# ScalarE's plane sums moved ahead of its f stores, the third group product moved behind a whole f pair, and the pixel product moved between two f halves

## The chip, the cores and the metric

The kernel runs on one core of a Trainium2 chip. Its engines are TensorE (PE, matrix products; PEld is its weight load), VectorE (DVE), ScalarE (ACT), GpSimd (POOL) and SyncE (SP, which issues most of the DMAs). Each engine runs its own instruction list in order and waits on semaphores for the others. The metric is the device time of one execution in microseconds, the median of several runs.

## The reference

For 16 images of 256 channels and 32 x 32 pixels:

```python
x = x + conv(groupnorm(x))      # L0
x = x + attention(groupnorm(x)) # L1
# L0, with cw 64x256 and the normalised x:
f = relu(einsum('nchw,oc->nohw', x, cw) + conv_b)            # 64 channels
g = relu(einsum('nc,oc->no', x.mean((2, 3)), cw) + conv_b)   # one value per image and channel
# 5x5 and dilated 3x3 depthwise kernels are computed per image and channel from g
# and from its mean over all 16 images; both are applied to f, biases added, then
out = einsum('nchw,oc->nohw', concat([y1, y2]), fuse_w) + fuse_b
```

Every image's depthwise kernels need the mean of g over all images, so nothing behind the taps can be finished before the statistics of the last image are known. In L1 the mask hides every real pixel: query blocks at the border attend to padding alone, and the inner blocks, all of whose keys are hidden alike, get the mean of their window. So the kernel needs only sums over windows of x, one 256 x 256 matrix, and an addition to the inner 16 x 16 pixels.

## The kernel before, in words

Each engine's list is written out by hand, and waits are on counted semaphores. Work falls into a head and a loop over 16 images.

**Head.** All of x (16 images, two planes of 128 channels by 1024 pixels each) is loaded once by SP into `xs`. The statistics go in four batches of four images. A batch k takes this path: ScalarE makes the mean and mean square of 4 or 3 planes (`x_sums(k, u)`, lines 410 to 423: one Copy and one Square per plane, each with an accumulated sum), VectorE those of the other planes (`x_stats`, line 560); VectorE gathers them (`group_sums`, line 577, which waits for all of ScalarE's sums of the batch) and signals `s_gin`; TensorE averages over groups (`groups(k)`, line 786); VectorE forms the variance (lines 585 to 589), GpSimd the power -1/2 (line 303), VectorE the pixel means and shifts (`scale`, lines 594 and 595, semaphore `s_gmr`), GpSimd the scaled weights `wsc` (line 313).

The product f is made for pairs of images: `f_pair(q)` for q = 0 to 4 (line 803: 8 matmuls, two recorded instructions each) and, for the last three pairs, six half pairs `f_half(i)` (line 841: 4 matmuls). Pair q needs the weights of batch q // 2. ScalarE adds the bias, applies relu and stores the result (`store_f(q)`, lines 435 and 436, semaphore `s_fev`; `store_half`, lines 448 and 449, semaphore `s_hev`). `f_pair(q)` for q of 3 or more waits for `store_f(q - 3)`, and `f_half(0)` for `store_f(2)`, since they share PSUM banks. `shifts(k)` (line 792) is a small product that gives the bias of f.

SP writes each stored f to DRAM (`write_f`, tensor `fd`) and reads it back three times, shifted (`copies(n)`, tensor `fc`).

Behind `groups(3)` come the pixel product (line 860, from `spread`, which waits for the fourth `s_gmr`), VectorE's scales for the taps (lines 648 to 655), the product that spreads them over the partitions (line 865, `sel`), `f_half(2)`, the first taps (lines 666 to 677 on VectorE, line 515 on ScalarE), and then the loop.

**Loop.** For image n TensorE applies the taps (line 886: 64 small matmuls), VectorE transposes the image twice (`transpose_image`, line 700, and `order_image`, line 710), TensorE fuses the channels of the image before (line 902), VectorE adds to x (line 715) and sums blocks (line 724). Image 0's and 1's `order_image` wait until the written f of images 2 to 5 has landed, since they share an SBUF region (`reg`). The tail adds the attention's values to the inner pixels and stores them.

Of the kernel before, what the change touches and what calls it, by code (L numbers as in the profile page):

```python
# [15 lines left out]
NC2 = C // 128  # L16
# [52 lines left out]
def build(nc, x, cw_t, columns, wkv, wout_t, out):  # L69
    with ExitStack() as ctx:  # L70
# [93 lines left out]
        s_wsc, s_pbias = sem("scaled_weights_ready"), sem("shift_product_done")  # L164
# [243 lines left out]
        def _(act):  # L408
# [3 lines left out]
            def x_sums(k, u):  # L412
                j, c = ACT_UNITS[k][u]
                n = k * BATCH + j
                act.wait_ge(s_x[n], 16)
                if k >= 2 and u == 0:
                    act.wait_ge(s_gout, k - 1)
                for e, (func, scale, dst) in enumerate(((ACT.Copy, 1.0 / HW, mv[:, n, c, 0:1]),
                                                        (ACT.Square, HW ** -0.5, gin[k % 2][:, j, c, 1:2]))):
                    m = XS_BEFORE[k] + 2 * u + e  # L420
                    if m >= 2:
                        act.wait_ge(s_xs, m - 1)
                    act.activation(junkl[m % 2], plane(n, c), func, scale=scale, accum_out=dst).then_inc(s_xs, 1)  # L423

            def store_f(q, cols=(0, 1)):
                k, p = q // 2, q % 2
                act.wait_ge(s_fmm, q + 1)
                act.wait_ge(s_fbias, 2 * (k + 1))
                if q == 0:
                    act.wait_ge(s_zero, 2)  # L430
                bias = fbias[:, 2 * (k % 2) + p:2 * (k % 2) + p + 1]
                src = fbank[q][:, :].rearrange("p (a b u s) -> p b s a u", b=4, u=16, s=2)
                dst = slots[q].rearrange("p (h s k w) -> p h s k w", h=4, s=2, w=PITCH)
                for col in cols:
                    act.activation(dst[:, 2:4, col, 0:8, 1:17], src[:, 0:2, col], ACT.Relu, bias=bias)
                    ins = act.activation(dst[:, 0:2, col, 1:9, 1:17], src[:, 2:4, col], ACT.Relu, bias=bias)
                if cols[-1]:
                    ins.then_inc(s_fev, 1)

            def store_half(i):  # L440
                q, h = LATE[i]
# [53 lines left out]
                x_sums(0, u)  # L495
            for u in range(3):
                x_sums(1, u)
            store_f(0)
            x_sums(2, 0)
            store_f(1)  # L500
            x_sums(2, 1)
            x_sums(2, 2)
            x_sums(3, 0)
            x_sums(3, 1)
            store_f(2, (0,))
            x_sums(3, 2)
            x_sums(3, 3)
            store_f(2, (1,))
            store_f(3)
            store_f(4)  # L510
            store_half(0)
# [264 lines left out]
        def _(pe):  # L776
# [18 lines left out]
            def f_pair(q, halves=(0, 1)):  # L795
                k, p = q // 2, q % 2
                pe.wait_ge(s_wsc, k + 1)
                if q >= 3:
                    pe.wait_ge(s_fev, q - 2)
                for h in halves:  # L800
                    for c in range(NC2):
                        for m, parts in enumerate((LO, HI)):
                            mm = pe.matmul(fbank[q][parts, h * HALF:(h + 1) * HALF], wsc[k % 2][:, c, 2 * p + m, :],  # L803
                                           plane(2 * q + m, c)[:, h * HALF:(h + 1) * HALF],
                                           start=(c == 0), stop=(c == NC2 - 1))
                if halves[-1]:
                    mm.then_inc(s_fmm, 1)
# [5 lines left out]
            f_pair(0, (1,))  # L813
            f_pair(1)
            shifts(1)
            f_pair(2, (0,))
            groups(2)
            f_pair(2, (1,))
            f_pair(3)
            shifts(2)  # L820
            f_pair(4)
            groups(3)

            def f_half(i, cs=(0, 1)):
                q, h = LATE[i]
                if cs[0] == 0:
                    pe.wait_ge(s_wsc, q // 2 + 1)
                    if i == 0:
                        pe.wait_ge(s_fev, 3)
                    elif i == 1:  # L830
                        pe.wait_ge(s_fbias, 6)
                    elif i == 2:
                        pe.wait_ge(s_fev, 4)
                    elif i == 3:
                        pe.wait_ge(s_hev, 2)
                    else:
                        pe.wait_ge(s_hev, i)
                        pe.wait_ge(s_at, 1)
                for c in cs:
                    for m, parts in enumerate((LO, HI)):  # L840
                        mm = pe.matmul(late_bank[i][parts, :], wsc[q // 2 % 2][:, c, 2 * (q % 2) + m, :],  # L841
                                       plane(2 * q + m, c)[:, h * HALF:(h + 1) * HALF],
                                       start=(c == 0), stop=(c == NC2 - 1))
                if cs[-1]:
                    mm.then_inc(s_hmm, 1)

            def attention_matrix():
                pe.wait_ge(s_attw, 32)
# [5 lines left out]
                mm.then_inc(s_atm, 1)  # L854

            f_half(0)
            f_half(1, (0,))
            pe.wait_ge(s_gmr, BATCHES)
            for c in range(NC2):
                mm = pe.matmul(px[:, 64:64 + N + BATCH], cw[:, c, :], spread[:, c, :], start=(c == 0), stop=(c == NC2 - 1))  # L860
            mm.then_inc(s_gmm, 1)
            f_half(1, (1,))
            flat = reg[0:64, 4696:5208]
            pe.wait_ge(s_sx, 2)
            pe.matmul(px[0:KROWS, 0:64], sel, flat[:, 0:64], start=True, stop=True).then_inc(s_smm, 1)
# [154 lines left out]
```

## Time and profile before

| | us |
|---|---|
| median of 3 runs | 183.85 (182.86 to 184.98) |
| the profiled execution | 183.04 |
| its span, first to last instruction | 181.1 |
| TensorE busy | 138.3 (76%) |
| VectorE busy | 141.9 (78%) |
| ScalarE busy | 109.2 (60%) |
| GpSimd busy | 93.1 (51%) |

The span is 1.94 us shorter than the time of its execution. Busy shares are averages over head, loop and tail, which have different limits; times within the span count from its start. The head reaches to 59.79 us, where the first taps begin on TensorE.

### The profile page before, as it was taken

Reading aid. Unit: us, or ns where it says so; the run is one execution under the profiler, and the core shown is the slowest. Engines: PE = TensorE matmul, PEld = TensorE weight load, DVE = VectorE, ACT = ScalarE, POOL = GpSimd, SP = SyncE. Lnnn points to the kernel's source line nnn. Section 1 sums busy time; section 2 is a strip of 40 time slices with the busy share of each in tenths; the row PEclk is TensorE's granted clock in tenths of the full one; section 3 lists DMA queues with packets and bytes.
Section 4 is the critical chain, followed back from the end, with each engine's and each line's share of the span. In section 5 each row is a group of like instructions: output and inputs, shape, how many; then the busy total and the mean of one; then the engine's idle time right before and its main releaser. Section 6 shows DMA issues by size and latency. Waiting matters only on the chain.

```text
span 181.1 us, 5835 instructions
## 1 busy us (share of the span) xinstructions
PE 138.3 (76%) x2396; PEld 75.2 (42%) x2396; DVE 141.9 (78%) x277; ACT 109.2 (60%) x224; POOL 93.1 (51%) x139
## 2 busy tenths in 40 slices
PE   0020178919999999999999779869999999997340
PEld 0020132303333556565466364534675466743330
DVE  0079898868726959679989978997999999999830
ACT  2478391999975671944955652752855586545620
POOL 8900363605023586135233859631799935587460
PEclk9999999996999999999999999999999999999955
DMA  4999999999589999999998989898579999686956
GB/s 151 409 410 409 411 409 408 412 410 397 146 265 246 290 255 271 247 290 271 281 283 267 292 288 293 301 297 274 171 259 351 374 371 383 213 310 227 356 211 232
DMA packets 29418, 54.97 MB, mean 303 GB/s; under 512 B 2384, under 2 KB 19536, under 8 KB 27856
## 3 DMA queue, kind: packets, MB, share of 16 engines
q1 hardware_dynamic: 28976, 54.14, 89.4%
q10 hardware_dynamic: 416, 0.46, 0.7%
q8 instruction: 19, 0.31, 0.7%
q14 instruction: 7, 0.06, 0.1%
HBM read 32.80 MB, written 21.79 MB: 301 GB/s over the span
## 4 chain that ended last, share of the span: by engine, by line
PE 37%; DVE 18%; issue 10%; ACT 2%; POOL 1%; DVEq 0%
PE pf L902 17%; PE pt L886 11%; DVE reg L710 5%; DVE reg L700 5%; DVE xs L715 4%; PE pt L841 3%; DVE bs L724 2%; PE px L927 1%; PE pf L841 1%; PE pt L852 1%; ACT junks L481 1%; POOL cw L402 1%; PE pf L936 1%; ACT junks L478 0%; DVE xs L192 0%
## 5 line engine op out<-in xcount | busy, mean ns | idle before, releaser
L902 PE MATMUL pf<-reg,cst 128*128 128x512 f32 x128 | 59.4, 606 | 2.4 <-issue 1.3
L481 ACT ACTIVATE junks<-xs,sm 128x1024 bf16<-128x1024 f32 x31 | 35.5, 1148 | 21.9 <-DVE xs L715 21.7
L715 DVE SCALAR_TENSOR_TENSOR xs<-pf,cst,xs 128x1024 f32<-128x1024 f32 x31 | 38.4, 1265 | 2.8 <-PE pf L902 2.7
L902 PEld LDWEIGHTS pf<-reg,cst 128*128 128x128 f32 x128 | 22.9, 189 | 30.0 <-issue 29.7
L423 ACT ACTIVATE wa<-xs 128x1024 bf16<-128x1024 f32 x28 | 29.3, 1066 | 9.2 <-DMA xs<-x_dram 9.2
L334 POOL TENSOR_TENSOR pre<-cst,sv 128x512 f32<-128x512 f32 x15 | 15.9, 1062 | 19.7 <-ACT reg L458 10.5
L192 POOL TENSOR_TENSOR xs<-xs,sm 128x128 f32<-128x128 f32 x58 | 21.4, 403 | 8.3 <-ACT sm L465 8.3
L700 DVE STREAM_TRANSPOSE reg<-pt 128x1024 f32<-128x1024 f32 x16 | 19.9, 1243 | 6.2 <-PE pt L886 5.9
L560 DVE BATCH_NORM_STATS2 sm<-xs 128x6 f32<-128x512 f32 x36 | 22.5, 682 | 0.3
L724 DVE TENSOR_REDUCE bs<-xs 128x9 f32<-128x576 f32 x32 | 22.5, 746 | 0.0
L303 POOL TENSOR_TENSOR sm<-sm 128x8 f32<-128x8 f32 x4 | 6.6, 1639 | 27.8 <-DVE sm L587 27.8
L710 DVE STREAM_TRANSPOSE reg<-reg 128x1024 f32<-128x1024 f32 x16 | 19.9, 1245 | 0.5
L337 POOL TENSOR_TENSOR pre<-pre,sm 128x512 f32<-128x512 f32 x15 | 19.6, 1310 | 1.2
L886 PE MATMUL pt<-fc,reg 64*32 64x128 f32 x1024 | 16.9, 271 | 2.6 <-issue 2.6
L886 PE MATMUL pt<-fc,wa 64*32 64x128 f32 x1024 | 17.0, 271 | 0.7 <-issue 0.6
L886 PEld LDWEIGHTS pt<-fc,reg 64*32 64x32 f32 x1024 | 14.2, 105 | 7.0 <-issue 6.2
L803 PE MATMUL pf<-xs,junkt 128*64 128x512 f32 x64 | 16.7, 666 | 0.2 <-POOL junkt L313 0.2
L886 PEld LDWEIGHTS pt<-fc,wa 64*32 64x32 f32 x1024 | 14.3, 105 | 4.8 <-issue 4.0
L458 ACT ACTIVATE reg<-pre,cst 128x512 f32<-128x512 f32 x16 | 11.2, 757 | 1.0 <-POOL pre L337 1.0
L786 PE MATMUL px<-sm,cst 128*128 128x16 f32 x8 | 1.8, 301 | 13.0 <-DVE sm L577 13.0
L458 ACT ACTIVATE wa<-pre,cst 128x512 f32<-128x512 f32 x14 | 9.8, 751 | 0.4 <-POOL pre L337 0.4
L841 PE MATMUL pt<-xs,junkt 128*64 128x512 f32 x40 | 9.7, 605 | 0.0
(110 smaller groups left out, 143.7 us busy)
## 6 DMA issues: line engine op xcount, KB each, us to landing
xs<-x_dram SPq DMA_DIRECT2D x15, 1024.0 KB, 18.9
fc<-fd SPq DMA_DIRECT2D x48, 306.0 KB, 4.7
out_dram<-xs SPq DMA_DIRECT2D x32, 256.0 KB, 4.7
out_dram<-xs SPq DMA_DIRECT2D x16, 512.0 KB, 3.6
fd<-own SPq DMA_DIRECT2D x20, 153.0 KB, 5.5
fd<-reg SPq DMA_DIRECT2D x12, 153.0 KB, 6.9
xs<-x_dram SPq DMA_DIRECT2D x2, 512.0 KB, 17.3
cst<-columns_dram ACTq DMA_DIRECT2D x1, 319.0 KB, 5.1
```

The source lines that it names most:

```text
L192: ins = engine.tensor_tensor(rows, rows, add.to_broadcast([128, 8, 2, 8]), ALU.add)
L337: pool.tensor_tensor(flat, flat, dk.unsqueeze(1).to_broadcast([KROWS, GROUPS, WCOL]), ALU.add).then_inc(s_pre, 1)
L423: act.activation(junkl[m % 2], plane(n, c), func, scale=scale, accum_out=dst).then_inc(s_xs, 1)
L458: ins = act.activation(wchannel(n, c), taps_of(n), ACT.Relu, scale=mask2[:, c:c + 1])
L481: act.activation(junk[m % 2], plane(n, c), ACT.Square, bias=nwb[:, c:c + 1], accum_out=accq[:, 1, m:m + 1]).then_inc(s_sq, 1)
L560: ins = dve.bn_stats(bst[:, j, c, h, :], plane(n, c)[:, h * HALF:(h + 1) * HALF])
L700: dve.transpose(yt.rearrange("p (q k s m) -> p s k q m", q=8, k=4, s=8), pt12[:, :]).then_inc(s_t1, 1)
L710: dve.transpose(dst, yt).then_inc(s_y2, 1)
L715: dve.scalar_tensor_tensor(out=plane(n, c), in0=pf[c][:, :], scalar=fb[:, c:c + 1], in1=plane(n, c), op0=ALU.add, op1=ALU.add, accum_out=r ...
L724: dve.reduce_sum(bs[:, 9 * (m % 16):9 * (m % 16) + 9].rearrange("p (a b) -> p a b", a=3), src, AX.XY).then_inc(s_bs, 1)
L886: mm = pe.matmul(pt[t][32 * j:32 * j + 32, 128 * s:128 * s + 128], wgroup(n, t, g, r), rhs, start=(r == 0), stop=(r == 1), tile_position=( ...
L902: mm = pe.matmul(pf[c][:, h * HALF:(h + 1) * HALF], fw[:, 128 * c:128 * (c + 1)], y2[n % 2][:, h * HALF:(h + 1) * HALF], start=True, stop= ...
```

## The change

Four things move; nothing is added to or taken from the computation.

- On ScalarE `x_sums(2, 0)` goes ahead of `store_f(0)`, `x_sums(2, 1)` and `x_sums(2, 2)` ahead of `store_f(1)`, and all of `x_sums(3, ...)` ahead of `store_f(2)`, which had been cut in two around the last two of them.
- On TensorE `f_pair(2)` is no longer cut in two around `groups(2)`: the whole pair stands ahead of it.
- On TensorE the pixel product (line 860 before) stood in the middle of `f_half(1)`; now it stands between `f_half(0)` and the whole of `f_half(1)`.
- The parameters that made the cuts are gone, which shifts line numbers by 1 to 8.

```diff
-            def store_f(q, cols=(0, 1)):
+            def store_f(q):
...
+            x_sums(2, 0)
             store_f(0)
-            x_sums(2, 0)
-            store_f(1)
             x_sums(2, 1)
             x_sums(2, 2)
-            x_sums(3, 0)
-            x_sums(3, 1)
-            store_f(2, (0,))
-            x_sums(3, 2)
-            x_sums(3, 3)
-            store_f(2, (1,))
+            store_f(1)
+            for u in range(4):
+                x_sums(3, u)
+            store_f(2)
             store_f(3)
...
             shifts(1)
-            f_pair(2, (0,))
+            f_pair(2)
             groups(2)
-            f_pair(2, (1,))
             f_pair(3)
...
             f_half(0)
-            f_half(1, (0,))
             pe.wait_ge(s_gmr, BATCHES)
             for c in range(NC2):
                 mm = pe.matmul(px[:, 64:64 + N + BATCH], cw[:, c, :], spread[:, c, :], start=(c == 0), stop=(c == NC2 - 1))
             mm.then_inc(s_gmm, 1)
-            f_half(1, (1,))
+            f_half(1)
```

ScalarE's list from its first plane sums to `store_f(1)` (rows of line 423 are plane sums, two per plane; 435 and 436 the stores, `pf` the bank they read):

```order
-L423 ACTIVATE wa,sm<-xs 128x1024 x14
+L423 ACTIVATE wa,sm<-xs 128x1024 x16
 L435 ACTIVATE reg<-pf,sm 128x2x8x16
 L436 ACTIVATE reg<-pf,sm 128x2x8x16
 L435 ACTIVATE reg<-pf,sm 128x2x8x16
 L436 ACTIVATE reg<-pf,sm 128x2x8x16
-L423 ACTIVATE wa,sm<-xs 128x1024 x2
+L423 ACTIVATE wa,sm<-xs 128x1024 x4
 L435 ACTIVATE reg<-pf,sm 128x2x8x16
 L436 ACTIVATE reg<-pf,sm 128x2x8x16
```

Eight planes' sums now stand ahead of the first store where seven stood, and two between the first two stores where one stood; so the tenth plane, the last of batch 2, has its sums ahead of `store_f(1)`.

TensorE's list before, from `shifts(1)` to `f_half(2)` (792 is a shift product, 803 an f pair or half of one, 786 a group product, 841 an f half, 860 the pixel product, 865 the spreading one):

```order
L792 MATMUL pt0<-sm,cw 128x4 x2
L803 MATMUL pt12<-xs,junkt 64x512 x4
L786 MATMUL px<-sm,cst 128x16
L803 MATMUL pt12<-xs,junkt 64x512 x4
L803 MATMUL pf0<-xs,junkt 64x512 x8
...
L841 MATMUL pt12<-xs,junkt 64x512 x4
L841 MATMUL pt0<-xs,junkt 64x512 x2
L860 MATMUL px<-sm,cw 128x20 x2
L841 MATMUL pt0<-xs,junkt 64x512 x2
L865 MATMUL px<-reg,cst 128x64
```

The same stretch of TensorE's list now:

```order
L788 MATMUL pt0<-sm,cw 128x4 x2
L799 MATMUL pt12<-xs,junkt 64x512 x8
L782 MATMUL px<-sm,cst 128x16
L799 MATMUL pf0<-xs,junkt 64x512 x8
...
L835 MATMUL pt12<-xs,junkt 64x512 x4
L852 MATMUL px<-sm,cw 128x20 x2
L835 MATMUL pt0<-xs,junkt 64x512 x4
L857 MATMUL px<-reg,cst 128x64
```

Four matmuls of `f_pair(2)` have gone from behind the third group product to ahead of it, and two of `f_half(1)` from ahead of the pixel product to behind it.

## Rows read from the trace of the kernel before

**Rows 1.** Chain that ended last, head: start us, us, engine, tile, line.

```profile
55.53 0.64 PE px L860 x4
57.39 0.43 PE px L865 x2
57.82 1.87 PE pf L841 x8
59.79 2.02 PE pt L886 x127
64.63 1.97 PE pt L886 x127
```

**Rows 2.** Timeline of TensorE: start us, us, instructions, [idle before and its releaser].

```profile
28.94 0.40 PE L786 MATMUL px<-sm,cst 128*128 128x16 f32 x2 [0.74 <-DVE sm L577]
29.26 5.37 PE L803 MATMUL pf<-xs,junkt 128*64 128x512 f32 x24
...
35.10 1.94 PE L803 MATMUL pt<-xs,junkt 128*64 128x512 f32 x8
40.82 0.40 PE L786 MATMUL px<-sm,cst 128*128 128x16 f32 x2 [3.78 <-DVE sm L577]
41.14 3.24 PE L803 MATMUL pt<-xs,junkt 128*64 128x512 f32 x8
44.17 4.04 PE L803 MATMUL pf<-xs,junkt 128*64 128x512 f32 x16
...
48.68 3.65 PE L803 MATMUL pf<-xs,junkt 128*64 128x512 f32 x16
52.26 0.40 PE L786 MATMUL px<-sm,cst 128*128 128x16 f32 x2
```

**Rows 3.** Timeline of VectorE, same columns.

```profile
40.59 0.17 DVE L577 COPY sm<-sm 128x8 f32<-128x8 f32 x1 [1.48 <-ACT wa L423]
...
49.60 0.17 DVE L577 COPY sm<-sm 128x8 f32<-128x8 f32 x1 [0.79 <-ACT wa L423]
...
67.93 1.25 DVE L710 STREAM_TRANSPOSE reg<-reg 128x1024 f32<-128x1024 f32 x1
```

**Rows 4.** Timeline of ScalarE, same columns.

```profile
22.64 1.06 ACT L423 ACTIVATE wa<-xs 128x1024 bf16<-128x1024 f32 x1 [2.93 <-DMA xs<-x_dram]
...
25.19 1.06 ACT L423 ACTIVATE wa<-xs 128x1024 bf16<-128x1024 f32 x1 [0.36 <-DMA xs<-x_dram]
...
31.25 0.48 ACT L435 ACTIVATE reg<-pf,sm 128x256 f32<-128x256 f32 x1 [3.87 <-PE pf L803]
...
34.77 0.49 ACT L435 ACTIVATE reg<-pf,sm 128x256 f32<-128x256 f32 x1
...
36.19 1.10 ACT L423 ACTIVATE wa<-xs 128x1024 bf16<-128x1024 f32 x1
...
48.33 1.08 ACT L423 ACTIVATE wa<-xs 128x1024 bf16<-128x1024 f32 x1
```

**Rows 5.** Stretches: busy time of each engine, PEclk the granted clock, DMA share, GB/s.

```profile
28.30:37.00 8.70, 8.06 (x38) 2.94 (x38) 7.25 (x25) 5.75 (x13) 4.77 (x3) 1.00 1.02 409
...
40.80:44.20 3.40, 3.38 (x12) 1.24 (x14) 2.61 (x10) 3.40 (x7) 1.68 (x2) 0.62 1.02 406
```

**Rows 6.** Timeline of SP: start of the issue, us that issuing took, line.

```profile
48.42 1.78 SPq L232 DMA_DIRECT2D fc<-fd  x3
...
53.34 2.11 SPq L232 DMA_DIRECT2D fc<-fd  x3
...
56.63 2.48 SPq L224 DMA_DIRECT2D fd<-reg  x4
```

**Rows 7.** Timeline of GpSimd.

```profile
44.16 1.05 POOL L313 TENSOR_TENSOR junkt<-cw,sm 128x512 f32<-128x512 f32 x1 [0.62 <-POOL sm L303]
```

**Rows 8.** Tile fc, reads issued by SP from 53 to 55.6 us.

```profile
DMA to landing us min/median/max: 4.7/5.0/5.4
```

**Rows 9.** Tile fd, writes issued by SP from 56.6 to 59.2 us.

```profile
DMA to landing us min/median/max: 5.8/6.9/7.4
```

More of the change, by code:

```diff
@@ L433, in store_f @@
                 dst = slots[q].rearrange("p (h s k w) -> p h s k w", h=4, s=2, w=PITCH)
-                for col in cols:
+                for col in range(2):
                     act.activation(dst[:, 2:4, col, 0:8, 1:17], src[:, 0:2, col], ACT.Relu, bias=bias)
                     ins = act.activation(dst[:, 0:2, col, 1:9, 1:17], src[:, 2:4, col], ACT.Relu, bias=bias)
-                if cols[-1]:
-                    ins.then_inc(s_fev, 1)
+                ins.then_inc(s_fev, 1)
             def store_half(i):
@@ L822, in _, with f_half @@
             groups(3)
-            def f_half(i, cs=(0, 1)):
+            def f_half(i):
                 q, h = LATE[i]
[L826 to L839, printed above, removed]
+                pe.wait_ge(s_wsc, q // 2 + 1)
+                if i == 0:
+                    pe.wait_ge(s_fev, 3)
+                elif i == 1:
+                    pe.wait_ge(s_fbias, 6)
+                elif i == 2:
+                    pe.wait_ge(s_fev, 4)
+                elif i == 3:
+                    pe.wait_ge(s_hev, 2)
+                else:
+                    pe.wait_ge(s_hev, i)
+                    pe.wait_ge(s_at, 1)
+                for c in range(NC2):
                     for m, parts in enumerate((LO, HI)):
@@ L843, in f_half @@
                                        start=(c == 0), stop=(c == NC2 - 1))
-                if cs[-1]:
-                    mm.then_inc(s_hmm, 1)
+                mm.then_inc(s_hmm, 1)
             def attention_matrix():
```

## The prediction

> **What bounds the kernel now.** I read the chain that ended last first, then the timelines of TensorE, VectorE and ScalarE in the head. The chain [rows 1] begins at the pixel product at 55.53, goes through the spreading product at 57.39 and `f_half(2)`, and enters the first taps at 59.79. From there it stays on TensorE and later VectorE, image after image. So whatever starts the first taps earlier starts all 16 images earlier, and the head is worth reading for what delays 59.79.
>
> The view of the chain begins too late to say why the pixel product is at 55.53. It waits for the fourth `s_gmr`, which follows the fourth group product. TensorE's timeline [rows 2] has that product at 52.26 with no idle time ahead of it, while VectorE signalled its input at 49.60 [rows 3]: it stood 2.5 us in TensorE's list behind `f_pair(4)`. So TensorE's own backlog set 52.26. The backlog starts at 37.04, where TensorE had done the first half of `f_pair(2)` and waited 3.78 us for the third group product at 40.82 [rows 2]. Behind that wait stood the other half of `f_pair(2)`, whose weights had long been there. The group product waited for VectorE's line 577, and that for ScalarE's sums: VectorE was ready at 40.59 - 1.48 = 39.11 [rows 3]. ScalarE spent the time on `store_f(1)`, from 34.77 to 36.19 [rows 4], while two planes of batch 2 were still to be summed.
>
> The wait has a second price. In 40.8 to 44.2 the granted clock was 0.62, after 1.00 in 28.3 to 37 [rows 5], and the half pair behind the wait took 3.24 us where the first half took 1.94; `f_pair(3)` then took 4.04 where `f_pair(4)` took 3.65 [rows 2]. The levels are 2.4 GHz (1.00) and 1.2 GHz, and the stretch holds both.
>
> **The plane sums of batch 2.** I rebuild ScalarE's timeline. Images land evenly: image 6 was taken up, after a wait for its load, at 22.64 and image 7 at 25.19 [rows 4], so 2.55 us apart. By that image 8 lands at 27.74, 10 at 32.84, 11 at 35.39, 12 at 37.9, 14 at 43.0, the last plane of 15 at 45.6. A store takes 36.19 - 34.77 = 1.42 us, and a plane's sums (34.77 - 31.25) - 1.42 = 2.10 [rows 4].
>
> - `x_sums(2, 0)`: 27.74 to 29.84. It fits into the 3.87 us in which ScalarE waited for `f_pair(0)`, so it costs nothing, and `store_f(0)` stays at 31.25 to 32.67.
> - `x_sums(2, 1)`: 32.84 to 34.94; `x_sums(2, 2)`: waits for image 11, 35.39 to 37.49.
> - VectorE is ready at 39.11, later than that. So line 577 comes at 39.11 and no longer at 40.59: **1.48 us** earlier, with VectorE's own statistics as the new last.
>
> `store_f(1)` moves from 34.77 to 37.49, and ends 2.7 us later at 38.9. Who waits for it: `f_pair(4)` (below, 43.8 at the earliest) and `write_f(2)`, `write_f(3)`. SP reaches those two only behind the issue of `copies(0)`, 48.42 + 1.78 = 50.2 [rows 6]. Both are later, so nothing is lost.
>
> **The third group product behind the whole `f_pair(2)`.** The pair starts at 35.10 and takes 3.65 as `f_pair(4)` did, to 38.75. The group product can start at 40.82 - 1.48 = 39.34, so the extra half is hidden in what was idle time, with 0.6 us to spare (that end is a modelled one). If ScalarE's gain were not there, it would still be hidden, now by the 3.78 us wait. TensorE then idles 0.6 us instead of 3.78. After the 0.74 us idle at 28.94 the next 12 matmuls ran at full pace, 5.37 us or 0.45 each [rows 2], at 1.00 [rows 5]; so I take the clock to stay up.
>
> From the group product on: 0.32, `f_pair(3)` 3.65 to 43.3, `shifts(2)` about 0.5, `f_pair(4)`. The latter's weights came in 44.16 + 1.05 - 40.82 = 4.39 us behind the group product [rows 2, 7]; that makes 43.73 here, at about the time that TensorE is there. `f_pair(4)` from 43.85 to 47.5. Before, it ended at 52.3: TensorE alone could run the fourth group product 4.8 us earlier.
>
> **The plane sums of batch 3.** Now the input of that product is last. ScalarE: `store_f(1)` to 38.9, then four planes at 2.1 us each, with images 12 and 14 landed by then: to 47.3. VectorE needs the last plane (45.6), two half-plane statistics and the gathering, also to about 47.7. Line 577 goes from 49.60 to about 47.8 and the group product to about 48.05: **4.2 us** earlier than 52.26. Some 3 us of this come from the refilled wait and the clock, the rest from sums that no longer stand around stores.
>
> **What follows the fourth group product.** `f_half(0)` waits for `store_f(2)`, now behind all sums: 47.3 + 1.42 = 48.7. It runs to 50.7, beside VectorE's and GpSimd's part of the path from group product to pixel product, which took 55.53 - 52.26 = 3.27 us [rows 1, 2]. So the pixel product starts at 48.05 + 3.27 = 51.3, TensorE idle for 0.6 ahead of it. ScalarE then has `store_f(2)`, `store_f(3)`, `store_f(4)` in a row, to 51.6, and `store_half(0)`, to about 52.7, in time for the taps.
>
> **The pixel product ahead of the whole of `f_half(1)`.** Before, two of this half's matmuls filled the wait and two ran behind, and the spreading product came 57.39 - 55.53 = 1.86 us behind the pixel product. Its VectorE path takes 1.8 of that. Now four matmuls run behind: 0.55 for the product itself and 1.94 make 2.5, so TensorE is last there and the spreading product comes at 53.8: **0.6 us** lost. From it to the taps I keep 59.79 - 57.39 = 2.40 us. First taps at 56.2, against 59.79.
>
> **The sum.** 4.2 - 0.6 = 3.6 us. Bounds for the two rebuilt terms: the fourth group product lies between 47.5 (TensorE alone, +0.5) and 48.9 (sums and loads a microsecond later than by even landing), and the half's price between 0 and 0.7. That gives 2.6 to 4.7.
>
> **Does the loop take it?** Its waits hang on the first taps except for DMAs that SP started by its own order. `copies(0)` is issued by 50.2; with the longest landing of `copies(1)`, 5.4 us [rows 8], it is there by 55.6, ahead of 56.2. `copies(1)` is issued by 53.34 + 2.11 = 55.45 [rows 6] and lands by 60.9; the second taps would be due at 64.63 - 3.6 = 61.0 [rows 1]. `write_f(5)` is issued by 56.63 + 2.48 = 59.1 and lands after 5.8 to 7.4 us [rows 6, 9], at 64.9 to 66.5; the second `order_image` would be due at 67.93 - 3.6 = 64.3 [rows 3]. It may slip by up to 2.2 us. I take this as absorbed, since TensorE fuses image 1 only some 8 us behind it, after more taps and an f half, but it is the weakest place.
>
> **Rivals.** (1) *The written f comes too late.* `order_image(1)` slips up to 2.2 us, VectorE's adds behind it too, and the loop keeps the slip. Against it: VectorE waits for TensorE in the first images. For it: no DMA of this stretch starts earlier than before, since SP is held by the loads and its own issuing. Gain 3.6 - 2.2 = 1.4 to 3, so 180.5 to 182.4.
>
> (2) *The clock falls nevertheless*, which would make it slower. The place is `f_pair(3)` to `f_half(2)`: in the new order TensorE pauses at about 38.8, 47.5, 48.4 and 50.7. Each half pair at the low clock costs 3.24 - 1.94 = 1.3 us [rows 2]. `f_pair(3)` and `f_pair(4)` hold four half pairs, 5.2 us, which would put the fourth group product at 52.7, later than before; with `f_half(1)` and `f_half(2)` slow as well, 2.6 more, and the lost 0.6, the first taps come 3.6 us late: 186.6. It decides against the change from about three slow half pairs on. Against it stands the 0.74 us pause that cost nothing. The Trainium skill, "TensorE: Matmul & The Clock Gate", section "What's actually happening", says that the throttled state is the default and activity releases it. By that rule the pauses are what could bring the low clock back here; the trace agrees with it at 40.8 to 44.2 only behind a pause of 3.78 us, and shows the full clock behind a short one.
>
> (3) *The change does not move what it names*: ScalarE finds images 10 and 11 later than evenly spaced, and line 577 stays near 40.6. The refilled half still saves TensorE its 3.24 us there. With line 577 of batch 3 at 49.6, the fourth group product comes at 49.8, a gain of 2.5 - 0.6 = 1.9: 181.1 to 182.
>
> **How the numbers follow.** The profiled execution took 183.04, of which the span is 181.1; it lies 0.81 under the median. From its own time the sum gives 179.4, from the median 180.25. I take 179.9. Chances: the forecast 0.68, rival 1 0.15, rival 3 0.10, rival 2 0.07. The forecast's own range, with its bounds and half a microsecond for the runs' spread, is 178.3 to 181.3; leaving out rival 2 and the slow ends of the others gives 178.3 to 182.3. About 1% is what a measurement can tell from no change. Faster by more than that is under 182.0: all of the forecast and half of the two lesser gains, 0.80; within 1% 0.13; slower 0.07.
>
> **What would show it.** In the profile of the changed kernel: a Copy and Square of ScalarE between 27.7 and 29.9; line 577 of batch 2 at about 39.1 without a wait for ScalarE; TensorE's group products at 39.3 and 48.0, each behind a short pause; a granted clock of 1.00 throughout 37 to 56; the pixel product at 51.3, the spreading one at 53.8 directly behind `f_half(1)`; the first taps at 56.2. The forecast is wrong if the taps start there and the end is not 3.6 us earlier (rival 1, seen at `order_image(1)`), or if f products of 1.94 us per half become slower.

## Result, and the profile after

| | before | after |
|---|---|---|
| median of 20 runs each, us | 184.96 (182.42 to 187.35) | 183.3 (180.1 to 186.48) |
| ratio after / before | | 0.9891 [0.9846, 0.9937] |
| the profiled execution, us | 183.04 | 184.55 |
| its span, us | 181.1 | 182.8 |

In this measurement the changed kernel is 1.1% faster, 1.7 us by the medians and 2.0 by the ratio, where 3.6 were forecast; 183.3 lies outside the range of 178.3 to 182.3. The same pair of kernels measured twice more gave ratios of 1.0001 and 0.982 (below). The ratios compare the executions within 1.5% of each kernel's fastest, the medians all of them; the profiled execution of after, 184.55, is one of its slower ones. Part of the miss is level: this measurement has the kernel before at 184.96, so the execution from which I summed lies 1.9 us under its median.

TensorE in the head, with the columns of [rows 2]. The lines of the code have moved: 782 was 786, 799 was 803, 835 was 841, 852 was 860, 857 was 865, 878 was 886, 894 (the fuse) was 902.

```profile
34.96 3.65 PE L799 MATMUL pt<-xs,junkt 128*64 128x512 f32 x16
39.23 0.40 PE L782 MATMUL px<-sm,cst 128*128 128x16 f32 x2 [0.62 <-DVE sm L573]
...
44.42 3.65 PE L799 MATMUL pf<-xs,junkt 128*64 128x512 f32 x16 [0.57 <-POOL junkt L313]
48.70 0.40 PE L782 MATMUL px<-sm,cst 128*128 128x16 f32 x2 [0.62 <-DVE sm L573]
49.59 1.94 PE L835 MATMUL pt<-xs,junkt 128*64 128x512 f32 x8 [0.49 <-ACT reg L436]
51.95 0.62 PE L852 MATMUL px<-sm,cw 128*128 128x20 f32 x4 [0.43 <-DVE sm L591]
52.50 1.94 PE L835 MATMUL pt<-xs,junkt 128*64 128x512 f32 x8
54.37 0.43 PE L857 MATMUL px<-reg,cst 64*128 64x64 f32 x2
...
56.77 2.02 PE L878 MATMUL pt<-fc,wa 64*32 64x128 f32 x128
...
61.54 1.31 PE L878 MATMUL pt<-fc,reg 64*32 64x128 f32 x73
64.78 1.08 PE L878 MATMUL pt<-fc,reg 64*32 64x128 f32 x55 [1.93 <-issue]
65.80 3.70 PE L894 MATMUL pf<-reg,cst 128*128 128x512 f32 x8
```

Down to the first taps this is the forecast with small shifts: 56.77, against 59.79 in [rows 2], a lead of 3.02 us. Then image 1's taps are cut in two: after 73 records TensorE stands still for 1.93 us with nothing to wait for but "issue". Before, these taps and the first fuse read

```profile
64.56 2.04 PE L886 MATMUL pt<-fc,reg 64*32 64x128 f32 x128
66.53 3.70 PE L902 MATMUL pf<-reg,cst 128*128 128x512 f32 x8
```

so at the fuse 0.73 of the 3.02 us is left, and image 2's taps start at 71.2 instead of 71.9. The chain that ended last runs through the same pause (start, us, what):

```profile
61.61 1.24 PE pt L878 x73
62.85 1.93 issue
64.78 1.08 PE pt L878 x55
65.86 3.63 PE pf L894 x8
```

The granted clock no longer falls in the head. These stretches of after, with the columns of [rows 5], have 1.00 where [rows 5] has 0.62 from 40.8 to 44.2:

```profile
37.00:40.80 3.80, 3.18 (x16) 1.07 (x14) 2.63 (x13) 3.80 (x11) 0.48 (x1) 1.00 1.02 406
40.80:44.20 3.40, 3.02 (x16) 1.09 (x12) 2.86 (x7) 3.40 (x7) 2.04 (x2) 1.00 1.03 412
...
123.00:130.00 7.00, 7.00 (x138) 3.94 (x137) 5.46 (x7) 1.67 (x6) 1.04 (x2) 0.76 0.68 219
```

The last of them is where this one execution falls behind that of before. Later in the loop of after:

```profile
114.39 0.65 PE L878 MATMUL pt<-fc,wa 64*32 64x128 f32 x26 [0.60 <-issue]
...
122.00 0.84 PE L878 MATMUL pt<-fc,reg 64*32 64x128 f32 x35 [1.83 <-issue]
122.77 5.40 PE L894 MATMUL pf<-reg,cst 128*128 128x512 f32 x8
...
141.28 2.03 PE L878 MATMUL pt<-fc,wa 64*32 64x128 f32 x128 [1.00 <-DMA fc<-fd]
```

And in the loop of before:

```profile
108.73 0.48 PE L886 MATMUL pt<-fc,reg 64*32 64x128 f32 x17 [1.03 <-issue]
...
115.10 0.65 PE L886 MATMUL pt<-fc,wa 64*32 64x128 f32 x26 [0.60 <-issue]
...
122.43 0.84 PE L886 MATMUL pt<-fc,reg 64*32 64x128 f32 x35 [1.55 <-issue]
123.21 3.70 PE L902 MATMUL pf<-reg,cst 128*128 128x512 f32 x8
```

The kernel before has such pauses too, at the same records, but later in the loop. Up to the fuse at 122.77 the changed kernel leads by 0.44 us. There a fuse takes 5.40 us instead of 3.70, at a clock of 0.76, and at 141.28 the copies are late by 1.00: it ends 1.7 us behind.

**What the pauses are.** Counting TensorE's records from the start (products, weight loads and the few semaphore records between them), every pause inside a group of taps in before and after stands, to within one record, behind record 449 or a multiple of 256 after it; the one at 64.78 is behind record 705. The trace has a DMA queue of its own named "instruction". For the whole execution of before, and for 0.2 us of after (packets, MB, share of 16 engines' time):

```profile
q8 instruction: 19, 0.31, 0.7%
```

```profile
q8 instruction: 1, 0.02, 47.5%
```

So 19 transfers of 16 KB run during the execution, and TensorE's 4846 records make 18.9 blocks of 256. The second row is from 61.7 to 61.9 us of after; from 61.0 to 61.7 there is none. By its packet's times this transfer goes from 61.80 to 63.32, and TensorE goes on at 64.78, 1.46 us behind the landing.

I set these transfers beside the records for the 16 blocks behind record 449, in before, after and 14 runs below. The transfer of a block starts 0.3 to 5.9 us behind TensorE's entry into the block before it (in 255 of 256 cases), and takes 0.9 to 2.2 us. It is not shown that the entry is what asks for it: the first transfer, which brings the block behind record 449 while the head still runs, started between 4.2 us ahead of the entry into the block before (pixel_alone) and 11 us behind it (quiet). Where TensorE had to pause, it went on 1.25 to 1.65 us behind the landing (all but one of some 60 pauses over 0.5 us). So a pause is the delay of the start, plus the transfer, plus some 1.4 us, less the time that TensorE needs for one block. For the block behind record 705: before enters at 60.92, the transfer starts 1.87 later, lands at 63.96, and TensorE comes to record 706 1.59 us behind that, with little to spare. After enters at 57.91, 3.0 us earlier, but the transfer starts 3.89 later. **Two of the three microseconds are this delay.** The Trainium skill, "Trainium Architecture — The Big Picture", section "The software stack", has instructions of 64 bytes, by which 16 KB would hold an estimated 256 of them: the trace agrees with that count. It also has the streams put into each engine's instruction memory when the kernel is loaded; here the measurement decides, as blocks are still moved during the execution.

**Theories for the experiments.** A: TensorE waits for its own instructions, whose transfer starts late because other DMA traffic holds it up. B: the attention weights, whose loads SP issues just then (55.04 to 56.14 in after), are the traffic that decides. C: the pause is chance, and the gain is as large as the head's lead in most executions. (The expectations say theory I or T for A, rival S for its opposite, and theory II for C.)

### The profile page after: what moved, and what is told of

It is laid out like the page before. It is cut to its first block, busy times and chain, and to the rows that moved or that the text cites. A ratio compares the mean times of both kernels' runs of the same rounds, so it can differ in the third digit from the quotient of the medians.

```text
span 182.8 us, 5834 instructions
## 1 busy us (share of the span) xinstructions
PE 138.9 (76%) x2396; PEld 75.7 (41%) x2396; DVE 142.3 (78%) x277; ACT 109.3 (60%) x224; POOL 93.1 (51%) x139
## 4 chain that ended last, share of the span: by engine, by line
PE 42%; DVE 10%; issue 9%; DMA 4%; POOL 3%; ACT 2%; SPq 1%; DVEq 0%; POOLq 0%
PE pf L894 20%; PE pt L878 13%; PE pt L835 4%; DMA fc<-fd 4%; DVE reg L706 3%; DVE reg L696 3%; DVE xs L711 2%; PE px L919 1%; PE pf L835 1%; DVE bs L720 1%; PE pt L845 1%; POOL cw L368 1%; POOL xs L192 1%; ACT junks L480 1%; SPq L232 1%
## 5 line engine op out<-in xcount | busy, mean ns | idle before, releaser
L894 PE MATMUL pf<-reg,cst 128*128 128x512 f32 x128 | 61.1, 620 | 1.9 <-issue 1.2
L894 PEld LDWEIGHTS pf<-reg,cst 128*128 128x128 f32 x128 | 23.5, 194 | 30.6 <-issue 30.4
L878 PE MATMUL pt<-fc,reg 64*32 64x128 f32 x1024 | 17.5, 272 | 4.7 <-issue 4.7
L799 PE MATMUL pf<-xs,junkt 128*64 128x512 f32 x64 | 16.2, 653 | 0.7 <-POOL junkt L313 0.7
## 6 DMA issues: line engine op xcount, KB each, us to landing
xs<-x_dram SPq DMA_DIRECT2D x15, 1024.0 KB, 18.9
```

The lines of the kernel that those rows point to most:

```text
L878: mm = pe.matmul(pt[t][32 * j:32 * j + 32, 128 * s:128 * s + 128], wgroup(n, t, g, r), rhs, start=(r == 0), stop=(r == 1), tile_position=( ...
L894: mm = pe.matmul(pf[c][:, h * HALF:(h + 1) * HALF], fw[:, 128 * c:128 * (c + 1)], y2[n % 2][:, h * HALF:(h + 1) * HALF], start=True, stop= ...
```

## Experiments

Ratios are against runs of the kernel before on the same chip. From each profile the table gives, in us, the first taps; when TensorE enters the block behind record 449; how long behind that the transfer of the next block starts; when it lands; the pause at that block's end (behind 705); the first fuse; and the span. Then the medians of the timed runs, with that of before, and the ratio.

| kernel | taps | enters | delay | lands | pause | fuse | span | medians | ratio |
|---|---|---|---|---|---|---|---|---|---|
| before | 59.79 | 60.92 | 1.87 | 63.96 | none | 66.53 | 181.1 | | |
| after | 56.77 | 57.91 | 3.89 | 63.32 | 1.93 | 65.80 | 182.8 | 183.3 / 184.96 | 0.9891 [0.9846, 0.9937] |
| after_again | 57.30 | 58.44 | 3.96 | 63.86 | 1.97 | 66.36 | 183.2 | 184.26 / 184.22 | 1.0001 [0.9936, 1.0066] |
| after_third | 57.79 | 60.44 | 1.58 | 63.16 | none | 66.04 | 180.1 | 181.94 / 184.48 | 0.982 [0.9746, 0.9894] |
| block_shift | 57.26 | 57.74 | 3.69 | 62.52 | 1.49 | 65.83 | 185.9 | 186.97 / 184.22 | 1.011 [1.0002, 1.0219] |
| weights_early | 57.28 | 58.41 | 2.63 | 62.50 | 0.55 | 64.91 | 180.3 | 182.17 / 184.22 | no interval |
| weights_double | 57.06 | 58.20 | 3.35 | 62.57 | 0.56 | 65.01 | 180.7 | 182.13 / 184.57 | no interval |
| quiet | 58.12 | 61.51 | 1.10 | 63.65 | none | 67.11 | 183.6 | 186.1 / 184.48 | no interval |
| noisy_before | 59.67 | 60.81 | 5.86 | 67.80 | 3.60 | 71.24 | 187.6 | 189.9 / 184.48 | 1.0318 [1.0229, 1.0406] |
| weights_early_before | 61.85 | 62.98 | 0.94 | 64.88 | none | 68.58 | 182.5 | 184.81 / 184.57 | 0.9982 [0.9937, 1.0026] |
| sums_alone | 56.58 | 57.71 | 3.34 | 62.15 | 1.13 | 64.80 | 177.4 | 183.34 / 184.81 | 0.9924 [0.9864, 0.9985] |
| pair_alone | 60.38 | 61.52 | 1.22 | 63.89 | none | 67.12 | 181.2 | 183.48 / 184.81 | 0.9952 [0.989, 1.0014] |
| pixel_alone | 62.51 | 63.65 | 0.70 | 65.49 | none | 69.24 | 183.6 | 186.41 / 184.57 | 0.9907 [0.9829, 0.9984] |
| sums_and_pair | 57.03 | 58.16 | 3.59 | 62.84 | 1.11 | 65.23 | 180.7 | 182.84 / 184.22 | 0.9872 [0.9793, 0.995] |
| weights_early_sums_pair | 57.17 | 58.30 | 1.78 | 61.25 | none | 63.90 | 179.0 | 181.9 / 184.57 | 0.9826 [0.9768, 0.9884] |
| best_again | 56.70 | 57.83 | 3.07 | 62.00 | 0.20 | 64.75 | 177.5 | 181.69 / 184.48 | 0.988 [0.982, 0.994] |

The column of delays sorts itself by the one of entries: nine kernels that enter at 57.7 to 58.5 wait 1.8 to 4.0 us for the transfer's start (all but two over 3.0), six that enter at 60.4 or later 0.7 to 1.9, and noisy_before 5.86.

### Is the pause chance? The changed kernel twice more

No edit.

> The changed kernel once more, for a second trace. Theory I (instruction supply): TensorE's list comes in blocks, and the block that begins inside image 1's taps arrives too late; the pause of about 1.9 us in the middle of these taps is there again at the same instruction (73 records in, within a few), some 1.4 us behind the landing of an instruction transfer, with the first taps again at about 56.8 and the fuse of image 0 at about 65.8. Theory II (chance): the pause was an accident of one execution; the fuse of image 0 then starts at about 63.7 and the time is some 2 us lower than that of the first trace's path. Time against the kernel before: I 0.988 to 0.996, II 0.98 to 0.985.

> The changed kernel a third time, for its ratio and for what a long pause does. Ratio to the kernel before 0.985 to 1.000. If the pause in image 1's taps is again close to 2 us, the granted clock may fall behind it, and the fuse of image 0 then takes about 5.4 us in place of 3.7; if it is under 1.2 us, the fuse takes 3.7.

The first has the same cut at the same record, and this time the slow fuse directly behind it:

```profile
62.07 1.31 PE L878 MATMUL pt<-fc,reg 64*32 64x128 f32 x73
65.35 1.08 PE L878 MATMUL pt<-fc,reg 64*32 64x128 f32 x55 [1.97 <-issue]
66.36 5.40 PE L894 MATMUL pf<-reg,cst 128*128 128x512 f32 x8
```

Its granted clock from 66 to 72 is 0.72; image 2's taps start at 73.4, later than the 71.9 of before, and no gain is measured: 1.0001, where theory I expected 0.988 to 0.996. The other has no pause at record 73 but one at the border 256 records earlier, in image 0's taps:

```profile
60.44 0.89 PE L878 MATMUL pt<-fc,wa 64*32 64x128 f32 x43 [1.15 <-issue]
```

It enters that block at 60.44 then, and the next transfer has a delay of 1.58. So what recurs is a pause at a border, not its place and not its length. The three ratios of the same pair of kernels, 0.9891, 1.0001 and 0.982 (0.985 to 1.000 was expected of the third), lie further apart than their intervals are wide: C falls, since the lead of the head is cut in each of the three profiles, but what is left varies. The fastest of sums_alone's ten executions (below), 179.26, has the pause too, with 1.13 us.

### Where does it cut? 24 more matmuls ahead (block_shift)

```diff
                 mm.then_inc(s_yb, 1)
+            for _ in range(24):
+                pe.matmul(pf[1][:, 0:1], fw[:, 0:128], yb, start=True, stop=True)
```

> The changed kernel with 24 extra one-column products on TensorE in its idle time at 10 us (they add 96 instructions ahead of everything, and write a bank that is overwritten later; the result is not changed by them). Theory I: every block border moves by 96 instructions, 48 records of the taps, towards the start of the list: no pause 73 records into image 1's taps, and one, if any, 25 records in. The late pauses, which stood at 111, 102 and 93 records of three later images, move to about 63, 54 and 45. A rival that ties the pause to what these taps read (the copies of image 1 or a wait): it stays 73 records in. Time: within 0.5% of the changed kernel by either.

```profile
62.02 0.64 PE L880 MATMUL pt<-fc,reg 64*32 64x128 f32 x25
64.15 1.75 PE L880 MATMUL pt<-fc,reg 64*32 64x128 f32 x103 [1.49 <-issue]
```

The cut moved from record 73 to 25, by 48, and 24 matmuls are 48 product records. Nothing else in the program knows of this place. So the pause hangs on the position in TensorE's list, not on a semaphore, a tile or an image. The late pauses were expected 63, 54 and 45 records into three later images and are not there; others are, of 0.45 to 4.03 us, at borders where after has none. By its ratio the kernel is slower than before, and not within 0.5% of the changed kernel as expected; that the other borders cause it is likely but not shown.

### Which traffic delays it? (weights_early, weights_double, quiet, noisy_before)

weights_early moves the two loads of the attention weights from behind `copies(1)` to ahead of `copies(0)`:

```diff
             write_f(1)
+            sp.dma_start(wv..., wkv...).then_inc(s_attw, 16)
+            sp.dma_start(wot..., wout_t...).then_inc(s_attw, 16)
...
             copies(1)
-            sp.dma_start(wv..., wkv...).then_inc(s_attw, 16)
-            sp.dma_start(wot..., wout_t...).then_inc(s_attw, 16)
```

> The changed kernel with the two loads of attention weights (0.5 MB) issued by SyncE ahead of the first copies instead of between the second copies and the writes of f pair 2. Theory I with traffic as what delays the instruction transfer: less is queued on the DMA engines from 55 to 62 us, the transfer that started at 61.8 starts a microsecond or more earlier, the pause in image 1's taps falls from 1.9 us to under 1, and the time falls by 1 to 2 us against the changed kernel. If the transfer's start does not depend on traffic: the pause stays at 1.9 and the time within 0.3%. Theory II: no pause in either.

The pause fell from 1.93 to 0.55 and the fuse came 0.89 us earlier than in after, as B had it. By the medians it is 2.1 us under after_again on the same chip (182.17 and 184.26), but its six times spread from 178.65 to 189.07. The test of B is to load more at the old place. The edit adds 0.25 MB to the 0.5 MB of the weights, half as much again and not the double that the expectation names:

```diff
+            for c in range(NC2):
+                sp.dma_start(at[:, c * C:(c + 1) * C], wkv[C + 128 * c:C + 128 * (c + 1), :]).then_inc(s_attw, 16)
...
-                pe.wait_ge(s_attw, 32)
+                pe.wait_ge(s_attw, 64)
```

> The changed kernel with the attention weights' traffic doubled: 0.25 MB more are read, into a region that is not yet in use, right behind the two loads of weights. Theory I with traffic: the transfer of the instructions for image 1's taps starts later still, and the pause, 1.9 us with one load and 0.55 with none in this stretch, grows to 2.5 to 4 us; the fuse of image 0, at 65.8 to 66.4 in the changed kernel, comes at 66.5 to 68; time 0.3 to 1% above the changed kernel's. If the traffic does not delay the transfer: a pause of 1.9 as before.

The added weights gave 0.56 as well, where 2.5 to 4 us were expected by B and 1.9 otherwise. **B falls**: that traffic alone does not set the pause, and the 0.55 of weights_early can't be credited to its move. quiet thins out the whole stretch, by issuing `write_f(4)`, `write_f(5)` and the weights only behind `copies(2)`:

```diff
-            sp.dma_start(wv..., wkv...).then_inc(s_attw, 16)
-            sp.dma_start(wot..., wout_t...).then_inc(s_attw, 16)
-            write_f(4)
-            write_f(5)
...
+                if n == 0:
+                    write_f(4)
+                    write_f(5)
+                    sp.dma_start(wv..., wkv...).then_inc(s_attw, 16)
+                    sp.dma_start(wot..., wout_t...).then_inc(s_attw, 16)
```

> The changed kernel with the attention weights and the writes of f pair 2 issued behind the third copies, so that SyncE issues nothing from about 55 us to the end of the first taps. Theory T (the transfer of the instructions waits behind the DMAs that are then in flight): it starts by about 60, lands by 61.2, and no pause stands 73 records into image 1's taps, which follow at 61.8 in one piece; the fuse of image 0 at about 64. Rival S (the transfer starts at a time that other DMAs do not set): it starts between 61 and 62.4 as in the other early kernels, and the pause is 0.5 to 2 us. In either case VectorE's second ordering transposition, which needs these writes, waits until about 70, so the whole is not faster than the changed kernel.

```profile
61.51 0.89 PE L879 MATMUL pt<-fc,wa 64*32 64x128 f32 x43 [1.88 <-issue]
```

The pause is 1.88 us at the border ahead. The transfer for it ran from 58.99 to 60.25, late as in after_third (58.04 to 59.53), where nothing was changed, so the pause's place can't be put down to the thinner traffic. TensorE then enters the block at 61.51 and the next transfer is in time, with a delay of 1.10. It started at 62.61, where theory T had it by about 60, and the fuse came at 67.11 instead of 64; the late entry leaves open which theory fits, and A is not confirmed by this run. The other direction is clearer: the kernel before, which had no pause there, with 1 MB more traffic behind `write_f(5)`:

```diff
+        scratch = nc.dram_tensor("scratch", [128, 2 * HW], F32).ap()
...
+            for k in range(2):
+                sp.dma_start(scratch[:, k * HW:(k + 1) * HW], x_v[:, k, :]).then_inc(s_store, 16)
...
-            sp.wait_ge(s_store, 16 * 3 * N)
+            sp.wait_ge(s_store, 16 * (3 * N + 2))
```

> The kernel before with 1 MB copied from DRAM to a scratch tensor in DRAM behind the writes of f pair 2, ahead of the third copies. Theory T: the transfer that started at 62.8, with the first taps at 59.8, starts 1 us or more later in relation to the first taps, and the kernel before gets the pause 73 records into image 1's taps that only the early kernels have shown, 1 to 4 us. Rival S: no pause there. The third copies land later by either, so the time rises by several us.

```profile
64.48 1.31 PE L889 MATMUL pt<-fc,reg 64*32 64x128 f32 x73
69.39 1.93 PE L889 MATMUL pt<-fc,reg 64*32 64x128 f32 x55 [3.60 <-issue]
```

TensorE is no earlier than in before (it enters at 60.81), but the transfer starts 5.86 us behind that instead of 1.87, and the cut is at the same record, 73, with 3.60 us. The other 15 profiles have 0.7 to 4.0 us there, so the added traffic delayed the instructions, as theory T expected, and the pause needs no lead. This rests on one profile, and later in the loop delays of up to 5.9 us stand without added traffic (block_shift).

Does moving the weights do anything by itself? The same move on the kernel before:

> The kernel before with the attention weights loaded ahead of the first copies, nothing else. In the kernel before no pause stands in image 1's taps, so by theory I there is nothing to win: the fuse of image 0 at 66.5 as before and a time within 0.4%. If the earlier load is worth something by itself (its traffic slows the copies or the writes of f): 0.5 to 1% faster than the kernel before.

Nothing measurable, 0.9982. There is no pause at record 73 there to remove. The fuse comes at 68.58 and not at 66.5, since this profile's head is later (taps at 61.85, see the last section).

### The three parts one by one

Each alone on the kernel before. sums_alone has ScalarE's order:

```diff
+            x_sums(2, 0)
             store_f(0)
-            x_sums(2, 0)
-            store_f(1)
             x_sums(2, 1)
             x_sums(2, 2)
+            store_f(1)
...
```

> The kernel before with ScalarE's order alone changed; TensorE's list as before. By the forecast's way of counting the third group product comes 1.5 us earlier, the second half of f pair 2 behind it, and the fourth group product is set by TensorE's backlog, 8 matmuls and two small products later: about 2.7 us earlier than before in relation to the third wait's start. The gap between third and fourth group product, 11.44 us before and 9.47 in the changed kernel, is then about 10.2. If the sums alone bring the whole gain: 9.5.

```profile
39.30 0.40 PE L783 MATMUL px<-sm,cst 128*128 128x16 f32 x2 [2.34 <-DVE sm L574]
39.63 1.94 PE L800 MATMUL pt<-xs,junkt 128*64 128x512 f32 x8
...
49.05 0.40 PE L783 MATMUL px<-sm,cst 128*128 128x16 f32 x2
...
63.79 1.08 PE L883 MATMUL pt<-fc,reg 64*32 64x128 f32 x55 [1.13 <-issue]
```

The fourth group product comes 52.26 - 49.05 = 3.2 us earlier with the sums alone, where 2.7 were expected; the gap from the third is 9.75 us, between the two values expected. The half pair still waits behind the third product, 2.34 us, but takes 1.94 and not 3.24, as the clock is 1.00 from 40.8 to 44.2. The first taps, 56.58, are as early as with all three parts.

pair_alone has the whole pair 2 ahead of the third product:

```diff
-            f_pair(2, (0,))
+            f_pair(2)
             groups(2)
-            f_pair(2, (1,))
```

> The kernel before with f pair 2 whole ahead of the third group product, ScalarE's order as before. The third group product stays behind ScalarE's sums, about 2 us behind the end of the pair; the fourth is set by the sums of batch 3 (line 577), which in the kernel before were ready 2.5 us ahead of TensorE. The gap between third and fourth group product falls from 11.44 us to about 9.0, and the first taps come about 2.4 us earlier than in the kernel before. If TensorE's backlog did not set the fourth group product: no change of the gap.

Its head is one of those with long f pairs (last section), so it is set beside weights_early_before, whose head is the same kind: fourth product at 52.86 against 54.31, 1.45 us. From the third product to the fourth it took 9.73 us, where 9.0 were expected, for the clock still fell, to 0.57 from 44.2 to 48.2.

pixel_alone has the pixel product ahead of the whole of `f_half(1)`:

```diff
-            f_half(1, (0,))
             pe.wait_ge(s_gmr, BATCHES)
...
-            f_half(1, (1,))
+            f_half(1)
```

> The kernel before with the third part of the change alone: the pixel product ahead of the whole of f half 1. By the forecast's term the spreading product comes 2.5 us behind the pixel product where it came 1.86, and the first taps 0.6 us later, at about 60.4; the group products stay where they were (40.8 and 52.3). If VectorE's path hid the two matmuls after all: no delay. Time 0 to 0.5% above the kernel before; less than these runs can tell.

```profile
57.69 0.62 PE L859 MATMUL px<-sm,cw 128*128 128x20 f32 x4 [1.00 <-DVE sm L595]
58.25 1.94 PE L841 MATMUL pt<-xs,junkt 128*64 128x512 f32 x8
60.11 0.43 PE L864 MATMUL px<-reg,cst 64*128 64x64 f32 x2
```

The spreading product comes 2.42 us behind the pixel product; in weights_early_before, the same head, 59.45 - 57.58 = 1.87. This part costs 0.55 us. As a time it is not settled: its ratio says faster and its median (186.41 against 184.57) slower.

sums_and_pair leaves that part out, with the other two as in the changed kernel:

```diff
             f_half(0)
+            f_half(1, (0,))
             pe.wait_ge(s_gmr, BATCHES)
...
-            f_half(1)
+            f_half(1, (1,))
```

> The change without its third part: ScalarE's sums and the whole f pair 2 as changed, the pixel product in the middle of f half 1 as before. By the forecast's sum the first taps start 0.6 us earlier than in the changed kernel (about 56.2). Theory I: the pause in image 1's taps ends with the landing of the instructions, so it grows by what the taps gain, and the time is within 0.3% of the changed kernel. Rival (the pause has a fixed length, or is chance): 0.6 us, 0.3%, faster than the changed kernel.

Spreading at 1.87 behind again, first taps 57.03, and a pause of 1.11: shorter than the 1.93 of after, where theory I had it grow by what the taps gain. So the lead alone does not set its length. The ratio, 0.9872, cannot be told from that of after.

### The version that the runs point to

The sums, the whole pair 2, the pixel product in its old place, and the weights' loads early; run twice.

> The sums and the whole f pair 2 of the change, the pixel product in the middle of f half 1 as before, and the attention weights loaded ahead of the first copies. Theory I: the first taps at about 56.2 to 57, a pause in image 1's taps of under 1 us, the fuse of image 0 at about 64.3 against 66.5 in the kernel before, and some 2 us, 1.1%, off the time before. If the loop gives back whatever the head gains: within 0.5% of the kernel before.

> Once more the version with the change's sums and whole f pair 2, the pixel product in the middle of f half 1, and the attention weights early, to narrow its interval: the ratio to the kernel before lies in 0.977 to 0.990 (0.983 the first time); in the trace a pause of under 1 us in image 1's taps.

```profile
57.17 2.02 PE L882 MATMUL pt<-fc,wa 64*32 64x128 f32 x128
...
61.94 2.03 PE L882 MATMUL pt<-fc,reg 64*32 64x128 f32 x128
63.90 3.70 PE L898 MATMUL pf<-reg,cst 128*128 128x512 f32 x8
```

In the first the transfer starts 1.78 us behind the entry, as in before, and image 1's taps are whole. The first fuse is 2.63 us earlier than in before: the lead of 2.62 at the first taps gets through in full. In best_again the transfer starts 3.07 us behind, and of a lead of 3.09 us 1.78 is left at the first fuse. Medians are 2.7 and 2.8 us under before (0.9826 and 0.988), better than before in both runs. That it is better than the changed kernel is not shown: that one's three ratios run from 0.982 to 1.0001, and on the one chip where both ran the medians are 181.69 and 181.94 (after_third).

## Why the prediction was wrong, point by point

- **ScalarE's sums, and line 577.** Right to 0.1 us at the third product: VectorE's gathering (line 573 now) stood at 39.01, forecast 39.11, and the product at 39.23, forecast 39.34.
- **The whole pair 2 and the clock.** Right as forecast: pause 0.62, pair 3.65, clock 1.00, both pairs behind at 3.65. The share, "some 3 us" of the 4.2 from "the refilled wait and the clock", was wrong for the refilled wait: sums_alone brings 3.2 us without it, some 1.7 of them because the clock stays up (3.24 - 1.94 at the half pair, 4.04 - 3.60 at `f_pair(3)`). There it stayed up behind a wait of 2.34 us, and in pair_alone it fell behind one of 1.97, so one profile each does not settle what recurs.
- **The fourth group product**: 3.56 us earlier instead of 4.2, at 48.70. The images landed less evenly than every 2.55 us. ScalarE waited for its next image until 33.50 (forecast 32.84), and VectorE until 46.30 for one of the last:

```profile
33.50 1.06 ACT L423 ACTIVATE wa<-xs 128x1024 bf16<-128x1024 f32 x1 [0.83 <-DMA xs<-x_dram]
```

```profile
46.30 1.29 DVE L556 BATCH_NORM_STATS2 sm<-xs 128x6 f32<-128x512 f32 x2 [0.36 <-DMA xs<-x_dram]
48.47 0.17 DVE L573 COPY sm<-sm 128x8 f32<-128x8 f32 x1
```

- **The pixel product's price**: forecast 0.6, measured 0.55. The path on either side kept its length: 3.25 us from group product to pixel product (3.27), 2.40 from spreading product to taps (2.40). So the sum at the taps is 3.56 - 0.55 = 3.0 for 3.6.
- **"Does the loop take it?"** This step failed. I said that the loop's waits "hang on the first taps except for DMAs that SP started by its own order", and checked those. TensorE's own instructions also come by DMA during the loop, a term that the prediction does not have, and the transfer for image 1's taps started 3.89 us behind the entry into the block before instead of 1.87. Of 3.02 us, 0.73 reached the first fuse; by the medians 1.7 us were left at the end. The pauses with the releaser "issue" inside groups of taps stood in the loop of before, 0.60 to 1.55 us long, and I did not ask what they were.
- **Rival 1** did not decide. The second `order_image` in after is at 67.21, but behind a transposition that waited 4.11 us for the taps; in the version without a pause it follows its transposition directly, at 65.31, with no wait for the written f (which that version also writes earlier). The two ends of its range, 180.5 and 182.4, were counted from different levels.
- **Rival 2** did not happen at its place, the f products. The low clock came elsewhere: a fuse of 5.40 instead of 3.70 us behind pauses of 1.97 (after_again) and 1.83 (after, at 122.77), and in noisy_before 5.59 behind 3.60 (at 71.24) and 5.33 behind 2.55 (at 109.31). In after the pause of 1.93 at 64.78 was followed by a fuse of 3.70, and so was one of 2.32 in sums_alone (at 100.75): the length of the pause does not decide it.
- **Rival 3** did not happen: ScalarE did find an image later, at 33.50, but the gathering came at 39.01 and did not stay near 40.6.
- **The level.** I put the profiled execution 0.81 us under the median; it lay 1.9 under the median of 20 runs.

**What stays open.** Why the transfer's start waits 3 to 4 us for an entry at 58 and 1 to 2 for one at 61 is not shown. 1 MB of added traffic lengthened it, half as much weight traffic again did not; in the changed kernels with the weights moved away it is 1.78, 2.63 and 3.07. From the tenth image on, executions of one kernel differ by 2 us and more through pauses at later borders, slow fuses behind some of them and late copies. So how much of the step from 0.73 us at the first fuse to 1.7 at the end is due to the two courses of the head (below) and how much to the later loop was not separated.

## What to carry to other kernels

Before a lead of a few microseconds is booked for everything behind it, look for pauses of the engine inside a group of equal instructions with no releaser but "issue", count the records between them, and set them beside the queue of instruction transfers. Here a stretch with many short matmuls uses up a block in some 5 us, and whatever delays the next block's transfer, other DMA traffic among it, then stands on the path without a wait in the code to show it. Measure a change's parts apart, too: here one of three brought 3.2 of 3.6 us in its profile, and one cost 0.55.

## What the runs showed of the hardware

- TensorE's instructions arrive in blocks of 256 during the execution. Behind record 449 a block's transfer starts, but for one case in 256, after the entry into the block before; pauses ran from 0.2 to 4.0 us. One pause with the releaser "issue" inside taps, 0.37 us in best_again at 58.84, stands at no such border and is unexplained.
- The head takes one of two courses, and TensorE's clock tells them apart. Behind the second group product the three half pairs of f take 5.37 us, as in [rows 2], in eight of the 16 profiles, and 6.92 to 7.66 in the other eight. In the first eight the trace's records of the clock begin, at 1.00, at 27.3 to 29.0 us, ahead of these products; in the others at 32.5 to 34.0, in their middle. There the products take 1.08 us each ahead of that record and 0.62 behind it (after_again), against 0.60 throughout in before: the first of them ran at 1.2 GHz, although a stretch that lies ahead of the first record shows 1.00. Why the clock rose later is not shown. The prediction took the first course, that of its one profile, for the kernel's. In the second the third product comes 2 us later where ScalarE's order is that of before. In the changed order it costs less:

```profile
29.55 7.23 PE L803 MATMUL pf<-xs,junkt 128*64 128x512 f32 x24
...
42.87 0.40 PE L786 MATMUL px<-sm,cst 128*128 128x16 f32 x2 [3.69 <-DVE sm L577]
```

```profile
29.30 6.92 PE L799 MATMUL pf<-xs,junkt 128*64 128x512 f32 x24
...
40.96 0.39 PE L782 MATMUL px<-sm,cst 128*128 128x16 f32 x2 [0.62 <-DVE sm L573]
```

The first is weights_early_before, with first taps at 61.85; the second after_again, with 57.30. So the head's lead is 3.0 us in one course and, by this one pair of profiles, about 4.5 in the other.
